# One 512-column matmul for the high and low weight parts of a down projection, with the halves added by VectorE

## The edit

The high and low weights of an expert become one tile with two planes. In the down projection the matmul of the high activations takes both planes as 512 columns into a whole bank; the low activations by the high weights go to the lower half as before. VectorE reads the lower half as before, waits, and adds the upper half in a second operation.

```diff
-        w_hi = [sb(f"w_hi{k}", [P, WCOLS], F32R) for k in range(2)]
-        w_lo = [sb(f"w_lo{k}", [P, WCOLS], F32R) for k in range(2)]
+        w_parts = [sb(f"w_parts{k}", [P, 2, WCOLS], F32R) for k in range(2)]
+        w_hi = [w[:, 0, :] for w in w_parts]
+        w_lo = [w[:, 1, :] for w in w_parts]
...
-                            for n, (a, w) in enumerate(((hid_hi, w_hi), (hid_lo, w_hi), (hid_hi, w_lo))):
-                                i = mm(ps[:, Y_BANK + t, 0:D], a[:, f, cut(t * P, P)], w[par][:, cut(o, D)],
-                                       start=f == 0 and n == 0, stop=f == FT - 1 and n == 2)
+                            mm(ps[:, Y_BANK + t, :].rearrange("p (w n) -> p w n", w=2), hid_hi[:, f, cut(t * P, P)],
+                               w_parts[par][:, :, cut(o, D)], start=f == 0, stop=f == FT - 1, skip_group_check=True)
+                            i = mm(ps[:, Y_BANK + t, 0:D], hid_lo[:, f, cut(t * P, P)], w_hi[par][:, cut(o, D)],
+                                   start=False, stop=f == FT - 1, skip_group_check=True)
...
-                V.tensor_tensor(y, ps[:, cut(Y_BANK, 2), 0:D], x1b, ALU.add).then_inc(b_ysb, 1)
+                V.tensor_tensor(y, ps[:, cut(Y_BANK, 2), 0:D], x1b, ALU.add).then_inc(b_half, 1)
+                dv.wait_ge(b_half, g)
+                V.tensor_tensor(y, ps[:, cut(Y_BANK, 2), D:2 * D], y, ALU.add).then_inc(b_ysb, 1)
...
                 for t in range(2):
-                    V.tensor_scalar(y[:, t, :], ps[:, Y_BANK + t, 0:D], slots_m[:, t, 1:2].bitcast(F32), None, ALU.mult)
+                    i = V.tensor_scalar(y[:, t, :], ps[:, Y_BANK + t, 0:D], slots_m[:, t, 1:2].bitcast(F32), None, ALU.mult)
+                i.then_inc(b_half, 1)
+                dv.wait_ge(b_half, g)
+                for t in range(2):
+                    V.scalar_tensor_tensor(y[:, t, :], ps[:, Y_BANK + t, D:2 * D], slots_m[:, t, 1:2].bitcast(F32), y[:, t, :],
+                                           ALU.mult, ALU.add)
                 V.tensor_copy(rows_s[:], slots_m[:, :, 0]).then_inc(b_ysb, 1)
```

More of the change, by code:

```diff
@@ L213, in program @@
         b_xin, b_x1, b_out, b_gather, b_slots_g, b_held, b_add = (sem(n) for n in ("b_xin", "b_x1", "b_out", "b_gather", "b_slots_g", "b_held", "b_add"))
-        b_t, b_xhi, b_xlo, b_y, b_ysb = (sem(n) for n in ("b_t", "b_xhi", "b_xlo", "b_y", "b_ysb"))
+        b_t, b_xhi, b_xlo, b_y, b_half, b_ysb = (sem(n) for n in ("b_t", "b_xhi", "b_xlo", "b_y", "b_half", "b_ysb"))
         b_g, b_u, b_silu, b_h, b_hhi, b_hlo = (sems(n, 4) for n in ("b_g", "b_u", "b_silu", "b_h", "b_hhi", "b_hlo"))
```

## What the kernel has to compute

```python
def _swiglu(flat, gate_w, up_w, down_w):      # H = 256, DFF = 1024
    g = flat @ gate_w.T
    up = flat @ up_w.T
    return jax.nn.silu(g) * up @ down_w.T
out = _swiglu(flat, shared_gate, shared_up, shared_down)
...
for e in range(E_ROUTED):
    eo = _swiglu(flat, routed_gate[e], routed_up[e], routed_down[e])
    routed = routed + combine[:, e:e + 1] * eo
```

## Baseline

| | |
|---|---|
| measured time, median of 3 | 1277.79 us (1274.96 to 1278.83) |
| span of the profiled execution | 1270.8 us |
| mean granted TensorE clock | 0.985 |
| TensorE matmuls busy | 1208.5 us, 95%, 9771 instructions |
| TensorE weight loads busy | 1179.7 us, 93%, 9772 instructions |
| VectorE busy | 637.2 us, 50% |
| ScalarE busy | 455.1 us, 36% |
| GpSimd busy | 372.5 us, 29% |

### One profiled run, no edit

How to read it: one execution, slowest core, us unless ns; L and a number is a source line. 1 busy time by engine, 2 the same in 40 slices (tenths; PEclk the granted TensorE clock), 3 DMA queues, 4 the chain that set the end, 5 groups by cost and what they waited for, 6 DMA issues and landing times.

```text
span 1270.8 us, 26954 instructions
## 1 busy us (share of the span) xinstructions
PE 1208.5 (95%) x9771; PEld 1179.7 (93%) x9772; DVE 637.2 (50%) x1268; ACT 455.1 (36%) x836; POOL 372.5 (29%) x490
## 2 busy tenths in 40 slices
PE   5789999998999999999999999999999999999995
PEld 2689999997999999999999999999999999999995
DVE  4567777775663333334533635454436335533442
ACT  0345555554342322223322424342234223322221
POOL 0273333333027720000232332232223322332232
PEclk9899999998999999999999999999999999999998
DMA  5422112212352211111322243241122411221121
GB/s 93 136 68 62 59 61 66 66 62 71 126 145 31 50 50 50 41 33 50 125 33 33 34 129 119 35 129 30 23 33 33 128 25 29 33 33 21 29 33 17
DMA packets 69965, 77.03 MB, mean 61 GB/s; under 512 B 27932, under 2 KB 66332, under 8 KB 68892
## 3 DMA queue, kind: packets, MB, share of 16 engines
q1 hardware_dynamic: 52532, 37.63, 11.0%
q0 software_dynamic: 16160, 19.22, 9.3%
q10 hardware_dynamic: 1240, 19.75, 4.0%
HBM read 53.61 MB, written 23.19 MB: 60 GB/s over the span
## 4 chain that ended last, share of the span: by engine, by line
PE 82%; DVE 5%; DMA 5%; issue 4%; POOL 2%; SPq 1%; ACT 0%; POOLq 0%; DVEq 0%; ACTq 0%
PE ps L658 45%; PE ps L644 23%; PE ps L523 5%; PE ps L532 4%; PE ps L630 2%; PE ps L513 2%; DVE smax L914 2%; DMA out_rows<-arena,rows_s 2%; PE ps L544 1%; DMA arena<-xn_d 1%; DVE stat L904 1%; DVE arena L921 1%; PE ps L499 1%; DMA mask_k<-in_mask_t 1%; DMA val_d<-raw 1%
## 5 line engine op out<-in xcount | busy, mean ns | idle before, releaser
L658 PE MATMUL ps<-xT_hi,w_hi 128*128 128x256 f32 x1664 | 472.3, 284 | 0.6 <-DVE arena L1001 0.6
L658 PE MATMUL ps<-xT_lo,w_hi 128*128 128x256 f32 x1664 | 472.0, 284 | 0.0
L658 PE MATMUL ps<-xT_hi,w_lo 128*128 128x256 f32 x1664 | 471.9, 284 | 0.0
L658 PEld LDWEIGHTS ps<-xT_hi,w_hi 128*128 128x128 f32 x1664 | 320.7, 193 | 0.8 <-DVE arena L1001 0.8
L658 PEld LDWEIGHTS ps<-xT_lo,w_hi 128*128 128x128 f32 x1664 | 320.7, 193 | 0.0
L658 PEld LDWEIGHTS ps<-xT_hi,w_lo 128*128 128x128 f32 x1664 | 320.7, 193 | 0.0
L768 ACT ACTIVATE arena<-ps 128x512 f32<-128x512 f32 x208 | 124.2, 597 | 544.3 <-PE ps L658 542.3
L1001 DVE TENSOR_TENSOR arena<-arena,ps 128x512 f32<-128x512 f32 x208 | 142.9, 688 | 333.9 <-PE ps L658 331.5
L462 POOL DMA_INDIRECT out_rows<-arena,rows_s x74 | 120.6, 1630 | 429.5 <-DVE rows_s L1024 385.2
L644 PE MATMUL ps<-w_hi,hid_hi 128*128 128x256 f32 x832 | 240.4, 289 | 0.2 <-issue 0.2
L644 PE MATMUL ps<-w_lo,hid_hi 128*128 128x256 f32 x832 | 236.1, 284 | 0.0
(11 more groups left out here) (133 smaller groups left out, 1315.1 us busy)
## 6 DMA issues: line engine op xcount, KB each, us to landing
raw<-in_experts ACTq DMA_DIRECT2D x6, 3072.0 KB, 10.7
arena<-in_x SPq DMA_DIRECT2D x64, 128.0 KB, 2.1
raw<-in_experts SPq DMA_DIRECT2D x2, 3072.0 KB, 10.9
x_d<-x SPq DMA_DIRECT2D x32, 128.0 KB, 2.0
xn_d<-xn SPq DMA_DIRECT2D x32, 128.0 KB, 1.7
arena<-xn_d SPq DMA_DIRECT2D x16, 256.0 KB, 2.9
arena<-x_d SPq DMA_DIRECT2D x16, 256.0 KB, 2.9
out_rows<-arena SPq DMA_DIRECT2D x16, 256.0 KB
```

The costliest lines, as they stand in the source:

```text
L658: i = mm(ps[:, bank, cut(f * BLK, BLK)], w[par][:, cut(o, P)], a[:, k, :], start=k == 0 and n == 0, stop=k == KT - 1 and n == 2)
```

## Forecast, written ahead of the run

The prediction took TensorE to set the pace where the change acts. From the kernel before, 14 us saved by wider matmuls and 3 us lost to the late result gave 1266 us, range 1256 to 1276 us.

## Measured

The kernel needs nearly the same time, 0.42% more.

The changed kernel takes 1282.73 us (median of 9 runs) against 1277.79 us for the kernel before (9 runs beside it): a ratio of 1.0042, 95% interval 1.0027 to 1.0057. It is slower by 0.4%, where 0.9% faster was forecast. The profiled execution of the changed kernel spans 1281.3 us, as usual for it (a measured time is about 1.8 us above its span); that of the kernel before, 1270.8 us, was about 5 us shorter than its usual one, so the 10.5 us between the two spans overstate the change.

A forecast was written before the change was run, and what follows sets the result against it.

The forecast's parts named there:

- TensorE sets the pace in the expert phase: Expert phase: the chain of waits runs through TensorE almost without a gap; VectorE and GpSimd hang beside it.
- A 512-column matmul saves 13 to 22 ns, 11 to 18 us in all: Down projection: one 512-column matmul takes 0.22 to 0.227 us where two took 0.24, in each of 832 places.
- The upper end of the gain: Down projection: the saving lies near 22 ns a place, 18 us in all, if weight loads set the 0.12 us.
- The late result is mostly hidden, 1 us at the tail and 1 to 4 us for late gathers: VectorE's second reading: each block's result about 1.0 us later, mostly hidden; 1 us charged at tail, 1 to 4 for gathers.
- The sum: Whole kernel: 14 us saved by the wider matmuls and 3 us lost to the late result.
- The strongest way to the other side: 512-column matmul saves nothing, gather half a microsecond late in most of 36 routed blocks: about 1295 us; slower by over 0.3%: 0.09.

## Looking back

### Why the prediction was wrong

The main cause: the wider matmul does save time, but only 5.1 us, and VectorE's second reading of the banks, which makes each block's result late, costs 11.0 us. With the 512-column matmul and no second reading the kernel took 1273.91 us against 1278.98; with the second reading and the old matmuls 1290.01 us. The forecast had 11 to 18 us saved and 2 to 5 us lost; both terms of its sum were mis-sized, the saving put at two to three and a half times what it is and the loss at less than half. The largest piece of the cost, about 6 us, is a single wait: in the first routed block the gather of the next block's input falls behind a 3 MB weight load. With only that load held back until the gather had landed, the changed kernel took 1278.05 us against 1277.59 for the kernel before.

- **TensorE sets the pace in the expert phase: right.** Its chain stayed without gaps in most blocks, and every down projection's saving shortened such a block by as much (17.71 to 17.61 us).

- **A 512-column matmul saves 13 to 22 ns, 11 to 18 us in all: the sign was right, the size wrong.** The down projection went from 5.76 to 5.65 us. Its 16 pairs of one 512-column and one 256-column matmul take 5.65 / 16 = 0.353 us; less 0.12 us this is 0.233 us for 512 columns, where the forecast had 0.22 to 0.227 and two old ones took 0.24. So 7 ns are saved and not 13 to 22: 52 down projections times 0.11 us are 5.7 us, and the kernel without the second reading measured 5.1 us. The step that failed was to price 256 further columns by what 52 further ones cost (308 against 256 columns) and to take the rest of the 0.12 us for a cost per instruction that a merged matmul pays once. The upper end of the gain came from comparing lengths (283 and 303 ns) of matmuls that overlap. The distance from one start to the next is the better price, and the chain of the kernel before has it for 308 columns:

```profile
296.90 0.85 PE ps L532 x6
```

  That is 0.142 us each, 22 ns more than for 256 columns, and gives 0.108 us for 256 further columns: a gain of 12 ns, about the lower end of the forecast and still too much, for the further columns took 0.113 us. Per column, 256, 308 and 512 columns at 0.120, 0.142 and 0.233 us cost 0.469, 0.460 and 0.455 ns, so the cost goes nearly with the columns and little of it is paid once. Why is not shown. That the 512 lie in two planes is not the reason: with one contiguous stretch the down projection still took 5.65 us. The Trainium skill, page "TensorE: Matmul & The Clock Gate", section "Back-to-back issue gap", gives columns / 2.4 + 2.5 ns at the full clock for an isolated matmul, by which an estimate for 256 and 512 columns is 109 and 216 ns, and about 131 ns for 512 columns in a stream of pairs of a weight load and a matmul. This trace of such a stream, in float32r, disagrees with both, with 120 and 233 ns, and the measurement decides.

- **The late result is mostly hidden, 1 us at the tail and 1 to 4 us for late gathers: wrong in size, because only an ordinary block was looked at.** In ordinary blocks it was hidden, as forecast. The step that failed was to take the slack of such a block for that of all blocks and to leave the weight load out of account: TensorE's waits for gathers went from 2.1 to 10.6 us. In the first routed block TensorE had already waited 1.86 us for the gather in the kernel before, so nothing was left to hide a delay; and the gather's issue ended only 1.18 us before the 3 MB load. With the late result the load went out 0.39 us ahead of the gather's end, and the data landed 7.45 us after the second gather's issue began, against 2.79 us with the result early and 2.63 us with the load held back. The block grew from 19.74 to 25.53 us, and the same growth came with the old matmuls (25.61 us). The Trainium skill, page "DMA: Bandwidth & Descriptors", section "Queues, rings and completion order", says that each DMA engine goes round the queues it has work for, a whole packet at a time; that fits a gather slowed by a load on another queue, and these runs show the slowing, not the turns.

- **The sum.** By the traces: 8.5 us more waiting for gathers, 0.9 us for the last block's second reading, 5.7 us saved, makes +3.7 us; the medians say +4.9. The traces also differ elsewhere, which is not charged to the change. One wait for an input of the shared expert took 2.4 us in the kernel before and 2.55 where only the weights' tile was new, but 5.2 to 6.7 us in the others. What decides that wait was not tried; the kernel with the result early has it too (5.72 us) and is still 5.1 us faster by the medians, near the 5.7 us of its matmuls, which speaks against charging it. And the granted clock was 0.91 in one later block of the changed kernel, which took 19.10 us instead of 17.73; the trace before has no such block, but that with only the new tile has one (19.23 us at 0.91).

- **The strongest way to the other side was named in part.** The forecast's rival was a gather late by half a microsecond in most of 36 routed blocks and no saving. The loss came instead from five waits, one of them 7.8 us long, and the saving was there.

### What to carry to other kernels

Before merging matmuls, price an instruction by the distance between starts, at widths as far apart as the merge is. Where the cost goes nearly with the columns, as here (0.120, 0.142 and 0.233 us for 256, 308 and 512), merging saves little, and a price taken from 52 further columns was still too low for 256. A microsecond added to a result off the critical path has to be followed to every place where that result releases a transfer, the first block of each phase above all: slack in an ordinary block says nothing about a block whose gather is already late or is issued just ahead of a large load. Where a small gather that TensorE waits for and a large load are due at the same time, try to let the load wait: here that gave back about 4.5 of the 4.9 us lost.

### What was not expected of the hardware

A gather landed 2.6 to 2.8 us after its issue began where the 3 MB load was held back or went out 1.18 us after the gather's issue had ended, and 7.4 us after its issue began where the load went out 0.39 us before that end: 5 us for 1 us of delay.

TensorE's clock fell after some waits and not after others. The four transposes that follow the wait of 7.77 us took 1.11 us where 0.44 is usual, and the granted clock was 0.75 of full on average in the stretch that follows, so part of it ran at 1.2 instead of 2.4 GHz:

```profile
629.40:637.00 7.60, 7.60 (x35) 6.73 (x36) 0.69 (x1) 0.60 (x1) 0.00 (x0) 0.75 0.37 127
```

(stretch in us, its length, busy us and instructions of TensorE's matmuls, its weight loads, VectorE, ScalarE and GpSimd, the granted clock, the DMA share and GB/s). The same transposes took 1.10 us after a wait of only 1.91 us in the kernel with the result early, at a clock of 0.78 in the 7.60 us from there, and 0.66 us after 1.86 us in the kernel before, at the full clock:

```profile
625.73:633.33 7.60, 7.60 (x36) 6.69 (x37) 1.33 (x2) 0.60 (x1) 0.05 (x1) 0.78 0.98 372
```

```profile
620.44:628.04 7.60, 7.60 (x64) 7.60 (x65) 1.38 (x2) 0.60 (x1) 0.09 (x1) 1.00 0.97 365
```

So the lower clock is not a matter of the long wait alone, and these runs do not show what decides it.
